# Maxima of the long attentions made in pairs on both row tiles, with shares of a step of 6, 4, 6, 4, 6, 4, 2

### What is the reference?

```python
def _L0_xattn_ref(x, kv, ...):
    xn = rmsnorm(x, gq); kvn = rmsnorm(kv, gkv)
    q, k, v = heads(xn @ wq.T), heads(kvn @ wk.T), heads(kvn @ wv.T)
    scores = jnp.einsum('bshd,bkhd->bhsk', q, k) * scale
    attn = jax.nn.softmax(scores, axis=-1)
    o = jnp.einsum('bhsk,bkhd->bshd', attn, v).reshape(B, S, D_MODEL)
    return xn + o @ wo.T + bo

def _L1_xattn_ref(x, xa, mask, ...):
    h = layernorm(x, ...);  x = x + mha(h, h, ..., mask=mask)
    h = layernorm(x, ...);  x = x + mha(h, xa, ..., mask=None)
    h = layernorm(x, ...);  return x + (gelu(h @ fc1_w.T + fc1_b) @ fc2_w.T + fc2_b)
```

### What does the change do?

The maxima of a step in the long attentions are dealt out in whole pairs, both to the steps and to the four places of a step, and the shares of the seven steps become 6, 4, 6, 4, 6, 4, 2 in place of 5, 5, 5, 5, 5, 5, 2. Before the first matmul of a pair PE also waits for the bank of the second. The masked (self) attention keeps its way.

```diff
@@ timeline(): maxima
-            upto = n * done // total
+            size = 1 if one.st.masked else NPAR
+            upto = n // size * done // total * size
@@
-    LEAD, SHARE = 4, (5, 5, 5, 5, 5, 5, 2)
+    LEAD, SHARE = 4, (6, 4, 6, 4, 6, 4, 2)
@@ cut
-            return some[-(-len(some) * i // n):-(-len(some) * (i + 1) // n)]
+            size = 1 if some and some[0].of.st.masked else NPAR
+            k = len(some) // size
+            return some[-(-k * i // n) * size:-(-k * (i + 1) // n) * size]
@@ make_maxima
-                    for item in some:
+                    for item, other in zip(some, some[1:] + [None]):
                         unit, st = item.of.unit, item.of.st
+                        if st is not SELF and item.j % NPAR == 0 and other.use.before:
+
+                            pe.wait_ge(*other.use.before)
```

### What does the profiler show before the change?

One profiled execution on the slowest core, in us unless ns is written; L12 is line 12 of the kernel. 1 busy time (PEld: TensorE's weight loads), 2 busy tenths in 40 slices (PEclk: granted clock), 3 DMA queues, 4 the chain that ended last, 5 costly groups with the idle time before them and its releaser, 6 DMA issues. The chain is left out here.

```text
span 565.4 us, 11422 instructions; the slowest of 8 cores (553.1 to 565.4 us)
## 1 busy us (share of the span) xinstructions
PE 497.5 (88%) x4133; PEld 231.3 (41%) x4133; DVE 392.2 (69%) x959; ACT 369.2 (65%) x651; POOL 108.6 (19%) x126
## 2 busy tenths in 40 slices
PE   3688999999999978997889788898989999988898
PEld 2553333343333433572344343333333333334376
DVE  3546788989999822338999838798658979981120
ACT  2641188978889777440878473287567979977822
POOL 5200030100780000051555442201000000010010
PEclk9998699999999999996999799899578979999999
DMA  7056743108100013244132010091010000000000
GB/s 209 14 143 118 100 140 86 31 1 223 46 3 1 1 30 90 68 112 103 44 63 46 2 49 0 9 197 37 1 46 4 2 1 1 2 2 1 1 20 19
DMA packets 30162, 29.23 MB, mean 52 GB/s; under 512 B 5252, under 2 KB 26741, under 8 KB 30101
## 3 DMA queue, kind: packets, MB, share of 16 engines
q1 hardware_dynamic: 28861, 27.73, 20.9%
q10 hardware_dynamic: 1248, 0.79, 0.6%
HBM read 21.71 MB, written 6.42 MB: 50 GB/s over the span
## 5 line engine op out<-in xcount | busy, mean ns | idle before, releaser
L1178 DVE TENSOR_REDUCE part_max<-psum 128x1 f32<-128x401 f32 (+1 forms) x512 | 257.8, 564 | 37.3 <-PE psum L1635 36.6
L1393 ACT ACTIVATE probs<-psum,score_scale 128x512 f32<-128x512 f32 (+1 forms) x416 | 252.9, 691 | 47.0 <-PE psum L1585 45.2
L1667 PE MATMUL psum<-probs,values_ctx 128*17 128x256 f32 (+1 forms) x1664 | 136.8, 402 | 5.5 <-ACT o_sum L1427 3.1
L1635 PE MATMUL psum<-keys_cross,queries 48*128 48x401 f16 (+1 forms) x265 | 77.2, 364 | 6.9 <-DVE part_max L1178 4.2
L1635 PE MATMUL psum<-keys_l,queries 48*128 48x401 f16 (+1 forms) x256 | 74.5, 350 | 6.0 <-DVE part_max L1178 2.4
L1585 PE MATMUL psum<-queries,keys_cross 50*128 50x256 f16 (+1 forms) x416 | 55.1, 291 | 2.4 <-ACT probs L1393 1.2
L1585 PE MATMUL psum<-queries,keys_l 50*128 50x256 f16 (+1 forms) x416 | 50.2, 273 | 3.6 <-ACT probs L1393 2.3
L1002 POOL TENSOR_TENSOR t_rstd<-t_spread,neg_half 128x2 f32<-128x2 f32 x6 | 4.2, 708 | 240.5 <-DVE t_spread L1289 240.5
L1667 PEld LDWEIGHTS psum<-probs,values_ctx 128*17 128x17 f32 (+1 forms) x1664 | 28.4, 96 | 53.7 <-issue 46.1
L1635 PEld LDWEIGHTS psum<-keys_cross,queries 48*128 48x128 f16 x265 | 22.6, 97 | 66.4 <-DVE part_max L1178 38.2
L976 POOL TENSOR_TENSOR probs<-probs,masks 128x512 f32<-128x512 f32 x32 | 40.7, 1273 | 44.4 <-ACT probs L1399 44.4
(11 more groups left out here) (153 smaller groups left out, 540.3 us busy)
## 6 DMA issues: line engine op xcount, KB each, us to landing
keys_cross<-k_parts_cross SPq DMA_DIRECT2D x12, 200.1 KB, 4.8
masks<-in_L_xattn_fc_w SPq DMA_DIRECT2D x2, 1024.0 KB, 13.5
keys_cross<-in_ctx_T SPq DMA_DIRECT2D x2, 800.5 KB, 7.4
probs<-in_ctx SPq DMA_DIRECT2D x3, 512.0 KB, 9.4
queries<-q_parts_self SPq DMA_DIRECT2D x24, 64.0 KB, 2.3
k_parts_L<-mask_parts SPq DMA_DIRECT2D x6, 200.5 KB, 4.3
k_parts_cross<-keys_self SPq DMA_DIRECT2D x6, 200.5 KB, 2.9
keys_l<-k_parts_L SPq DMA_DIRECT2D x6, 200.1 KB, 7.1
```

Of the source, the lines that this page charges most:

```text
L1178: op = nc.vector.tensor_reduce(dst, bank(use)[:, 0:cw], AX.X, ALU.max)
L1393: nc.scalar.activation(weights_of(c), bank(use)[0:r], ACT.Exp, scale=score_scale[0:r, SC[one.st]:SC[one.st] + 1]).then_inc(use.read[0], 1)
L1635: mm = nc.tensor.matmul(bank(use)[:, 0:cw], queries_h[e * PW:e * PW + KP, unit.slot, b, qt * P:(qt + 1) * P], keys(st)[e * PW:e * PW + KP, ...
L1667: last = nc.tensor.matmul(o_ps[32 * j:32 * j + VH, part * HQ:(part + 1) * HQ], values(st)[0:r, unit.g, t, one.head(j), :], probs[0:r, of.n ...
```

### How fast was the old version?

| | before |
|---|---|
| median of 3 runs | 572.56 us (571.1 to 577.97) |
| profiled execution | 567.24 us |
| its span, slowest core (5) | 565.4 us |
| spans of the cores | 553.1 to 565.4 us |
| PE busy | 497.5 us (88%) |
| VectorE (DVE) busy | 392.2 us (69%) |
| ScalarE (ACT) busy | 369.2 us (65%) |

### What was expected?

The prediction took TensorE to set the pace in the long attentions: 572.6 - 24 (fewer groups) + 17 (waiting in sixes) = 565.6, and some more for splits of maxima on sixes, gave 567 us, range 553 to 579.

### Did it help?

New time over old: 1.0304, so slower.

| | before | changed |
|---|---|---|
| median | 573.36 us (4 runs) | 595.55 us (588.75 to 601.79, 4 runs) |
| ratio of the undisturbed runs | | 1.0304, interval 1.0221 to 1.0387 |
| profiled execution, span of its slowest core | 567.24, 565.4 us | 591.24, 589.4 us |
| spans of the cores | 553.1 to 565.4 us | 577.6 to 589.4 us |

The change made the kernel 3.0% slower. Medians are over all executions; the ratios leave out those in which one die showed a lower clock and took longer, or the time was over 1.5% above the fastest.

What follows compares the result with a forecast made beforehand.

Steps and rivals of the forecast that it cites:

- TensorE sets the pace: In the long attentions TensorE is busy 135.6 of 145 us, ScalarE 122.2, VectorE 115.0; both wait for TensorE.
- 24 us come off TensorE: Fewer groups of maxima between scores and weighted sums: a seven-step pass falls from 7.6 to 5.9 us, 24 us over 14.
- A six loses 0.4 us in waiting for the third pair: In steps with six maxima, the third pair waits for VectorE's read: about 0.4 us in each of 42, 17 us.
- The shallow ring: Three banks of maxima can't level a six's 3.0 us of VectorE work against 2.43 us of exps; a four has 2.0.
- The other side: Every six paced by VectorE at 3.3 us, fours 2.6, costlier drains: about 578 us; slower by over 2% got 0.18.

### Why was the prediction wrong?

**The main cause of the slowdown is that the change asks VectorE to read banks of maxima faster than it can: six maxima in one step, and a whole pair of free banks before TensorE may go on.** With VectorE's reductions cut to half of their width in both kernels, the difference between them is gone. The changed kernel then took 0.9711 of the original time and the kernel before 0.9668, inside each other's intervals, and the means of the eight cores were 542.7 and 542.8 us, where without the cut they are about 20 us apart.

The loss has two parts, which the mean of the cores tells apart. With the shares 6, 4, 6, 4, 6, 4, 2 alone, nothing paired and no wait added, a core took 569.6 us beside 562.0, 7.6 us more. With pairs and these shares, but without the added wait for the second bank of a pair, it took 10.1 us more. With the whole change it took about 20 us more (583.0 us; 22 beside the one profiled execution of the kernel before). So the uneven shares are about a third of it, the added wait about half, and pairing gave nothing back. By the slowest core alone the three can't be told apart (1.0279, 1.0223 and 1.0304, with intervals that overlap).

For the shares the reason is that the kernel before was nearly level: five maxima take VectorE 2.4 to 2.5 us and four exps take ScalarE about 2.3 us. A step lasts about as long as the slower of the two, and three banks of maxima can carry little work from one step to the next. By this rule two steps with five maxima (fives) take 2 x 2.5 = 5.0 us, and one with six and one with four (a six and a four) 3.0 + 2.3 = 5.3 us. Measured in quiet steps at full clock it was 4.95 us before and 3.08 + 2.30 = 5.38 us after. The rule isn't the whole story: with the halved reductions a six still took 2.69 us, longer than its exps and its maxima, and what set it there isn't shown.

Point by point:

- **"TensorE sets the pace, and a shorter TensorE is a shorter kernel": wrong, and the first step that failed.** I read it from TensorE's busy share (94% of a long stretch) and from its having little idle time ahead of the maxima (6.6 us). Halving VectorE's reductions in the kernel before, which takes no work from TensorE, made it 3.3% faster, 19 us in the mean of the cores. The ends of matmuls are modelled, and part of the waits for VectorE stood not with the matmuls but with the weight loads ahead of them:

```profile
PEld psum L1635 <- DVE part_max L1178: 83.3, 206, 1.5
```

The Trainium skill says in Trainium Kernel Development and Optimization, under Performance Expectations, that matmul busy time is a poor measure of how close a kernel is to its limit, since matmuls are pipelined. The trace agrees: 88% busy, and yet less work for another engine made the kernel 3.3% faster.
- **"24 us come off TensorE, since fewer groups run": mis-sized, and without effect on the time.** Pairs beside the same shares dealt singly made a core no faster (572.1 us against 569.6). With VectorE's reductions halved the changed kernel was 2.7 us shorter in its long steps (303.1 against 305.8) and not shorter as a whole. I priced a single maximum's matmul (a single) at 0.27 us and a pair at 0.37. In other rows of the kernel before, core 0, a pair costs 0.27 us where nothing holds it (153.53 to 153.80), and singles beside scores cost less, since they overlap on the other row tile:

```profile
153.53 0.34 PE L1635 MATMUL psum<-keys_l,queries 48*128 48x401 f16 x2
...
153.80 0.63 PE L1667 MATMUL psum<-probs,values_ctx 128*17 128x256 f32 x8
...
154.36 0.34 PE L1635 MATMUL psum<-keys_l,queries 48*128 48x401 f16 x1
...
154.36 0.56 PE L1585 MATMUL psum<-queries,keys_l 50*128 50x256 f16 x4
...
154.67 0.34 PE L1635 MATMUL psum<-keys_l,queries 48*128 48x401 f16 x1
...
154.94 0.63 PE L1667 MATMUL psum<-probs,values_ctx 128*17 128x256 f32 x8
```

One single and the scores both start at 154.36, another single at 154.67, and the next weighted sums at 154.94: 0.58 us for the three. TensorE's busy time did fall, by 11.5 us on the slowest cores, and the seventh step went from 1.83 to 1.33 us. For the overlap itself the Trainium skill, TensorE: Matmul & The Clock Gate, section Measured speedup vs the span model, puts a row-tiled pack at little more than one matmul; the trace agrees, 0.34 us for two and 0.34 us for one.
- **"A six loses 0.4 us in waiting for the third pair, 17 us in all": right in the length of one wait, wrong in what it costs and where.** The wait in the timeline is 0.44 us, but TensorE's idle time for banks grew by 42.8 us in all (6.6 to 49.4). Taking the added wait away cut it to 12.7 us and left a step at full clock at 2.84 us (2.85 with it); the long steps became 2.8 us shorter, out of about 11 us for the whole kernel. There the loss is VectorE's backlog (ten maxima in a row), wherever TensorE stands meanwhile. Most of what the wait costs lies ahead of L0 and of cross, where only maxima are made: from the first maximum to the first exp it is 28.7 + 29.4 us with the wait and 25.8 + 25.0 without, 7.3 us that the forecast did not have.
- **"The shallow ring can't level a six against a four": the right mechanism, given no price of its own.** I named 3.0 us of VectorE against 2.43 us of exps, and counted only the pairs' wait. Measured in quiet steps it is 0.43 us for a six and a four, and the kernel's plan of steps has 36 such couples where it had fives: up to 15 us. The shares alone made the long steps 8.5 us longer in the mean of the cores (318.9 to 327.4), since the six on the first step of a pass cost nothing (2.75 us after 2.76); the whole change made them 15.2 us longer (to 334.1).
- **The other side, 578 us with every six paced by VectorE at 3.3 us, fours at 2.6 and dearer drains: right in direction and near in the length of a six (3.08 and 3.21 us), too long for a four (2.30 us).** It had no figure for the stretches where only maxima are made, and it left out the clock.
- **The clock was left out.** In one stretch of core 0 the granted clock was 0.99 before and 0.94 after, with 112.9 and 103.0 us busy of 120 (the first line is the kernel before):

```profile
100.00:220.00 120.00, 112.93 (x1200) 44.48 (x1199) 95.89 (x225) 102.33 (x173) 28.55 (x34) 0.99 0.14 44
100.00:220.00 120.00, 102.98 (x1164) 38.62 (x1164) 101.32 (x230) 97.17 (x161) 28.53 (x34) 0.94 0.12 38
```

A core spent 96 us at half the clock in place of 63. A step of the changed kernel takes 4.65 us there against 2.85 us at the full clock, so 39% of such time is lost: 33 x 0.39 = 13 us, an estimate that overlaps with the causes above, since they bring the idle time of TensorE with them. With the shares alone it was 76 us, without the added wait 76 us, with the wait filled with spare matmuls 82 us.

What stays open: why pairs cost a little where the shares alone cost less (10.1 and 7.6 us), why the sixes cost nearly twice as much on the second, fourth and sixth step (14.5 us), and how much of the wait's cost is the clock. Pairs with a full five in each step weren't tried, since five is odd, nor a ring of more than three banks, which would test directly that the ring is too shallow.

### What carries over to other kernels?

Where work is spread over steps, compare what each engine has to do in one step, not in the whole stretch: a share of 6 and 4 is as much work as 5 and 5, but with three banks between the engines here each step lasted about as long as its longest engine. Before shortening the engine with the highest busy share, halve the work of the second one and see whether the time falls. The wait added for the sake of a pair cost most where nothing else was there to hide it, ahead of the attentions. Where the time goes by the slowest of several cores, look at their mean too before you divide a loss among causes.

### What did the runs show of the hardware?

The granted clock fell after short waits. The stretches and rows below are of the changed kernel, core 0, around one fall (columns as above):

```profile
94.00:98.00 4.00, 3.22 (x30) 1.76 (x29) 2.07 (x5) 2.49 (x5) 0.00 (x0) 1.00 0.67 173
98.00:101.00 3.00, 2.16 (x24) 1.04 (x26) 2.16 (x5) 2.15 (x4) 0.00 (x0) 0.93 0.68 168
101.00:108.00 7.00, 6.43 (x50) 1.42 (x44) 4.83 (x10) 4.48 (x8) 0.00 (x0) 0.54 0.22 40
```

```profile
98.31 0.40 PE L1588 MATMUL psum<-queries,keys_l 50*128 50x256 f16 x4 [1.09 <-DVEq L1106]
...
100.53 0.51 PE L1641 MATMUL psum<-keys_l,queries 48*128 48x401 f16 x2 [0.44 <-DVE part_max L1181]
```

TensorE had been idle for 1.09 us, and then for 0.44 us at a bank, before nearly 7 us at half the clock (1.2 in place of 2.4 GHz). There the pair that takes 0.34 us takes 0.51 to 0.54. This is one fall; for the kernels as a whole there are only the sums given above (63 us a core at half the clock before, 96 in the changed kernel, 82 with the waits filled). In the kernel before the same stretch (94 to 100 us) had 5.79 of 6.00 us busy and stayed at 1.00.

A reduction of half the width is not half the time: 0.50 us of VectorE for 401 columns and 0.32 us for 200, by busy time over count, and 0.48 and 0.28 us from start to start where one follows another at once (means over the cores of the kernel before and of the same with halved reductions).
